# A cross-attention kernel: the row minimum carried through two half passes, its constant added by ScalarE, and three small steps moved

### What does this kernel compute?

```python
def _attention(x, src, dist, bias, Wq, Wk, Wv, Wo, Wth, bth, Wto, bto):
    q = jnp.einsum('bfd,dnh->bfnh', x, Wq) * H ** (-0.5)
    k = jnp.einsum('btd,dnh->btnh', src, Wk)
    v = jnp.einsum('btd,dnh->btnh', src, Wv)
    hbias = jax.nn.relu(dist[..., None] @ Wth + bth)
    qs_bias = (hbias @ Wto + bto)[..., 0]
    logits = jnp.einsum('btnh,bfnh->bnft', k, q)
    logits = logits + bias + qs_bias[:, None]
    w = jax.nn.softmax(logits, axis=-1)
    out = jnp.einsum('bnft,btnh->bfnh', w, v)
    return jnp.einsum('bfnh,nhd->bfd', out, Wo)
for i in range(L):
    x = x + _attention(_norm(x), src, dist, bias, ...)
    x = x + jax.nn.relu(_norm(x) @ Wf1[i] + bf1[i]) @ Wf2[i] + bf2[i]
```

### What was edited?

The second half's pass begins its minimum with the first half's result in place of a large constant, so that its result is the minimum of both; `tops` has two buffers. The instruction that took the lesser of the two minima is gone from VectorE; the constant is added by a ScalarE instruction of 128 x 1 elements ahead of the exponential, which waits for it. The copies of the transposed rows (slots 2, 6 and 20) go from VectorE to ScalarE. The moments of the next query rows are taken in slot 3 in place of 9, their root in slot 4 in place of 11, and the rows are normalised in slot 6 in place of 13.

```diff
--- before.py
+++ after.py
@@ -41,11 +41,11 @@
 
 
 SMALL = {
-    FIRST: {0: "v", 2: "v", 4: "v", 5: "a", 7: "a", 8: "v", 9: "a", 11: "a", 12: "v", 13: "a", 15: "a"},
-    MID: {0: "v", 1: "v", 2: "v", 3: "v", 4: "v", 5: "a", 6: "v", 7: "a", 8: "v", 9: "a", 10: "a",
+    FIRST: {0: "v", 2: "a", 4: "v", 5: "a", 7: "a", 8: "v", 9: "a", 11: "a", 12: "v", 13: "a", 15: "a"},
+    MID: {0: "v", 1: "v", 2: "a", 3: "v", 4: "v", 5: "a", 6: "a", 7: "a", 8: "v", 9: "a", 10: "a",
           11: "a", 12: "v", 13: "a", 14: "v", 15: "a"},
-    LAST: {0: "v", 1: "v", 3: "v", 5: "a", 6: "v", 7: "a", 9: "a", 10: "a", 11: "a", 13: "a", 14: "v",
-           15: "a", 17: "v", 19: "v", 20: "v", 21: "a", 22: "v"},
+    LAST: {0: "v", 1: "v", 3: "v", 5: "a", 6: "a", 7: "a", 9: "a", 10: "a", 11: "a", 13: "a", 14: "v",
+           15: "a", 17: "v", 19: "v", 20: "a", 21: "a", 22: "v"},
 }
 QUERY_SLOTS = (4, 8, 12, 0)
 LAST_SLOTS = 23
@@ -98,7 +98,7 @@
         x_all = sbuf(top, "x_all", [128, B, D])
         ident = sbuf(top, "ident", [128, 128])
         ones = sbuf(top, "ones", [128, 128])
-        half = sbuf(top, "half", [128, 3])
+        half = sbuf(top, "half", [128, 4])
         stats = sbuf(top, "stats", [128, B, 6])
         moments = sbuf(top, "moments", [128, B, 2])
         dev = sbuf(top, "dev", [128, B])
@@ -151,7 +151,7 @@
     wf1 = sbuf(mem, "wf1", [128, FILT])
     wf2 = sbuf(mem, "wf2", [128, FC, 128])
     bf2 = sbuf(mem, "bf2", [1, 128])
-    tops = sbuf(mem, "tops", [128, 2])
+    tops = sbuf(mem, "tops", [128, 2, 2])
     negmax = sbuf(mem, "negmax", [128, 2])
     sums = sbuf(mem, "sums", [128, NH])
     rsum = sbuf(mem, "rsum", [128, NH])
@@ -323,7 +323,7 @@
                     diagonal(0, n)
                 root(0, 1)
             for j in range(NH):
-                if j == 11 and s + 1 < STEPS - 1:
+                if j == 4 and s + 1 < STEPS - 1:
                     root(0, s + 2)
                 if j == 0 and kind != FIRST:
                     add_pair(s - 1, 5)
@@ -433,7 +433,7 @@
                 pe.wait_ge(w_score_in, 16 * ((s + 1) // B))
             if j == 4:
 
-                pe.wait_ge(small_out_v, small_count(kind, s, 2, "v"))
+                pe.wait_ge(small_out_a, small_count(kind, s, 2, "a"))
             for i in range(4):
                 mm = pe.matmul(ps_m[:, i * 128:(i + 1) * 128], w_score[:, 4 * group + i, :], x_t[:, :],
                                start=True, stop=True)
@@ -458,7 +458,7 @@
             elif j in (10, 21):
 
                 pe.wait_ge(ffn_in, 48 * ((s - 1 + (j == 21)) // B + 1))
-                pe.wait_ge(small_out_v, small_count(kind, s, 6 if j == 10 else 20, "v"))
+                pe.wait_ge(small_out_a, small_count(kind, s, 6 if j == 10 else 20, "a"))
                 for c in range(FC):
                     mm = pe.matmul(ps_m[:, c * 128:(c + 1) * 128], wf1[:, c * 128:(c + 1) * 128], f_t[:, :],
                                    start=True, stop=True)
@@ -529,6 +529,8 @@
                     ins = act.activation(hid_t[:, c * 128:(c + 1) * 128], ps_m[:, c * 128:(c + 1) * 128],
                                          ACT.Relu, bias=bf1_t[:, lo + c:lo + c + 1])
                 ins.then_inc(small_out_a, 1)
+            elif j in (2, 6, 20):
+                act.activation((x_t if j == 2 else f_t)[:, :], ps_m[:, 0:128], ACT.Copy).then_inc(small_out_a, 1)
             else:
                 scaled_pair(kind, s, j)
 
@@ -552,6 +554,9 @@
                     act.activation(mix_t[:, :], ps_u[:, 0:256], ACT.Copy).then_inc(mix_out, 1)
                 if j < NH:
 
+                    act.wait_ge(taken, at(s, 2 * NH, 2 * j + 2))
+                    act.activation(negmax[:, j % 2:j % 2 + 1], tops[:, j % 2, 1:2], ACT.Identity,
+                                   bias=half[:, 3:4]).then_inc(max_ready, 1)
                     act.wait_ge(max_ready, at(s, NH, j + 1))
                     act.activation(probs[:, j % 2, :], probs[:, j % 2, :], ACT.Exp, scale=-1.0,
                                    bias=negmax[:, j % 2:j % 2 + 1], accum_out=sums[:, j:j + 1]).then_inc(exp_ready, 1)
@@ -628,22 +633,22 @@
             elif s or j >= 2:
                 dve.wait_ge(lower_part, at(s, NH, j - 1))
             dve.wait_ge(scored, at(s, 2 * NH, 2 * j + 1 + h))
-            if h == 0 and (s or j):
-
-                dve.wait_ge(max_ready, at(s, NH, j))
+            if h and (s or j >= 2):
+
+                dve.wait_ge(max_ready, at(s, NH, j - 1))
+            if h:
+                dve.wait_ge(taken, at(s, 2 * NH, 2 * j + 1))
             if h == 0 and j == 0 and s:
                 dve.wait_ge(bias_added, at(s, UNITS, 0))
             src = ps_g if kind_of(s) == LAST and h else ps_s
             dve.memset(pace[:, h:h + 1], 0.0)
             dve.tensor_tensor_reduce(probs[:, j % 2, lo:lo + T // 2], src[:, 0:T // 2], bias[:, par, lo:lo + T // 2],
-                                     -1.0 / Q_UP, HIGH, ALU.add, ALU.min, tops[:, h:h + 1]).then_inc(taken, 1)
+                                     -1.0 / Q_UP, tops[:, j % 2, 0:1] if h else HIGH, ALU.add, ALU.min,
+                                     tops[:, j % 2, h:h + 1]).then_inc(taken, 1)
 
         def take(kind, s, j):
 
-            if j in (2, 6, 20):
-                dve.wait_ge(small, small_count(kind, s, j))
-                dve.tensor_copy((x_t if j == 2 else f_t)[:, :], ps_m[:, 0:128]).then_inc(small_out_v, 1)
-            elif j in (14, 22):
+            if j in (14, 22):
                 dve.wait_ge(small, small_count(kind, s, j))
                 dve.tensor_tensor(x_all[:, (s + (3 if j == 14 else 0)) % B, :],
                                   ps_m[:, 0:128], x_mid[:, :], ALU.add).then_inc(small_out_v, 1)
@@ -670,19 +675,16 @@
                     if more:
                         add_unit(kind, s, par, 2 * j)
                     negative_maximum(s, par, j, 1, T // 2)
-                    dve.wait_ge(taken, at(s, 2 * NH, 2 * j + 2))
-                    dve.tensor_scalar(negmax[:, j % 2:j % 2 + 1], tops[:, 0:1], tops[:, 1:2], PROB_UP,
-                                      ALU.min, ALU.add).then_inc(max_ready, 1)
                 if more:
                     add_unit(kind, s, par, 2 * j + 1)
                 if kind == FIRST and j == 0:
                     moments_of(0, x_all[:, 1, :])
-                if j == 9 and s + 1 < STEPS - 1:
+                if j == 3 and s + 1 < STEPS - 1:
                     moments_of(0, x_all[:, (s + 2) % B, :])
                 if kind == FIRST and j == 1:
                     dve.wait_ge(sd_ready[0], 1)
                     normalise(0, x_all[:, 1, :], x_n, xn_ready)
-                if j == 13 and s + 1 < STEPS - 1:
+                if j == 6 and s + 1 < STEPS - 1:
                     dve.wait_ge(sd_ready[0], s + 2)
                     normalise(0, x_all[:, (s + 2) % B, :], x_n, xn_ready)
                 if kind != FIRST and j == 5:
@@ -818,7 +820,8 @@
             pool.memset(half[:, 0:1], 0.5).then_inc(consts, 1)
             pool.memset(half[:, 1:2], -0.5).then_inc(consts, 1)
             pool.memset(half[:, 2:3], Q_UP).then_inc(consts, 1)
-            pool.wait_ge(consts, 5)
+            pool.memset(half[:, 3:4], PROB_UP).then_inc(consts, 1)
+            pool.wait_ge(consts, 6)
             pool.affine_select(out=ident[:, :], in_=ident[:, :], compare_op=ALU.not_equal, fill=1.0, base=0,
                                pattern=[[-1, 128]], channel_multiplier=1).then_inc(consts, 1)
             pool.wait_ge(gw_in, 16 * (3 + L))
@@ -850,7 +853,7 @@
 
         @block.tensor
         def _(pe):
-            pe.wait_ge(consts, 6)
+            pe.wait_ge(consts, 7)
             for n, (what, i, w, c) in enumerate(fills):
                 if n >= 8:
                     emptied(pe, n - 8)
```

### What did one profiled run look like?

How to read it: one execution, slowest core, us unless ns; L and a number is a source line. 1 busy time by engine, 2 the same in 40 slices (tenths; PEclk the granted TensorE clock), 3 DMA queues, 4 the chain that set the end, 5 groups by cost and what they waited for, 6 DMA issues and landing times. The chain is left out here.

```text
span 2197.2 us, 34414 instructions
## 1 busy us (share of the span) xinstructions
PE 1962.5 (89%) x12305; PEld 1295.9 (59%) x12305; DVE 1938.9 (88%) x2911; ACT 1777.6 (81%) x1721; POOL 1778.8 (81%) x1025
## 2 busy tenths in 40 slices
PE   3769899999999999999999999989998999987779
PEld 3745555565656565655655565656565656655567
DVE  6989999999999999999999999999999999842541
ACT  5879888998989898988998898989898889742343
POOL 3438989999999889998999899989899898996200
PEclk8679999999999999999999999999999999998789
DMA  6739898999999989989898989999898989886300
GB/s 209 275 108 172 153 185 165 182 167 196 173 183 182 173 174 162 188 168 185 161 195 159 189 164 182 168 179 185 171 193 161 187 140 175 154 163 116 87 1 6
DMA packets 1100894, 359.03 MB, mean 163 GB/s; under 512 B 1075310, under 2 KB 1087284, under 8 KB 1092404
## 3 DMA queue, kind: packets, MB, share of 16 engines
q1 hardware_dynamic: 1096316, 356.61, 81.9%
q10 hardware_dynamic: 4408, 0.22, 0.1%
HBM read 75.47 MB, written 12.85 MB: 40 GB/s over the span
## 5 line engine op out<-in xcount | busy, mean ns | idle before, releaser
L503 ACT ACTIVATE unit<-side,gw_all 128x2048 f32<-128x2048 f32 x480 | 1003.1, 2090 | 169.1 <-DVE ps_g L600 165.9
L293 POOL TENSOR_TENSOR part<-probs,part 128x1024 f16<-128x1024 f32 x512 | 1111.3, 2192 | 20.7 <-DMA probs_t<-part 1.7
L600 DVE SCALAR_TENSOR_TENSOR ps_g<-unit,gw_all,ps_g 128x1536 f32<-128x1536 f32 x450 | 937.0, 2082 | 0.0
L404 PE MATMUL ps_u<-probs_t,ctx_h 128*128 128x256 f16 x6144 | 759.6, 274 | 47.8 <-DMA probs_t<-part 47.6
L381 PE MATMUL ps_s<-ctx_t,q_t 128*128 128x512 f16 x2976 | 730.2, 382 | 62.7 <-DVE tops L638 60.4
L404 PEld LDWEIGHTS ps_u<-probs_t,ctx_h 128*128 128x128 f16 x6144 | 598.8, 98 | 239.2 <-issue 78.7
L638 DVE CUSTOM_DVE_ANT_0 probs<-ps_s,bias 128x1024 f32<-128x1024 f32 x496 | 605.2, 1220 | 32.8 <-issue 24.7
L284 POOL CAST part<-probs 128x2048 f16<-128x2048 f32 x256 | 484.4, 1892 | 123.0 <-ACT probs L556 119.2
L381 PEld LDWEIGHTS ps_s<-ctx_t,q_t 128*128 128x128 f16 x2976 | 271.6, 98 | 475.2 <-DVE tops L638 179.0
L556 ACT ACTIVATE probs<-probs,negmax 128x2048 f32<-128x2048 f32 x256 | 510.3, 1993 | 39.1 <-DVE negmax L674 38.9
L417 PE MATMUL ps_g<-unit,diag 128*128 128x512 f32 x450 | 232.4, 598 | 10.7 <-DVE ps_g L600 10.7
(11 more groups left out here) (199 smaller groups left out, 1405.8 us busy)
## 6 DMA issues: line engine op xcount, KB each, us to landing
side<-in_fside_BxSxS SPq DMA_DIRECT2D x16, 1024.0 KB, 7.4
mask<-in_mask_Bx1x1xS_ff SPq DMA_DIRECT2D x16, 1024.0 KB, 6.7
ctx_h<-ctx_parts SPq DMA_DIRECT2D x15, 1024.0 KB, 6.4
probs_t<-part SPq DMA_TRANSPOSE x512, 4.5
ctx_parts<-ctx_h SPq DMA_DIRECT2D x4, 1024.0 KB, 6.6
score_weights<-w_score SPq DMA_DIRECT2D x4, 1024.0 KB, 4.4
value_weights<-w_value SPq DMA_DIRECT2D x4, 1024.0 KB, 4.8
w<-in_L_ffn_w SPq DMA_DIRECT2D x16, 256.0 KB
```

What stands on the lines that cost most here:

```text
L293: pool.tensor_tensor(part[:, j % 2, 1, lo:hi], probs[:, j % 2, lo:hi], part[:, j % 2, 0, lo:hi], ALU.subtract).then_inc(done, 1)
L404: mm = pe.matmul(out, ctx_h[:, of % 2, c_part, k, :], probs_t[:, pair % 2, p_part, k, :, :].rearrange("p h f -> p (h f)"), start=k == 0 an ...
L503: act.activation(unit[:, m % 2, :], side[:, lo:lo + T], ACT.Relu, scale=gw(to, k), bias=gw(to, K + k)).then_inc(unit_ready, 1)
L600: dve.scalar_tensor_tensor(out=bias[:, 1 - par, :] if m == K - 1 else ps_g[:, 0:hi], in0=unit[:, m % 2, 0:hi], scalar=gw(s + 1, 2 * K + m) ...
```

### How fast was the old version?

| | |
|---|---|
| measured time, median of three | 2204.45 us (2194.79 to 2207.74) |
| the profiled execution's own time | 2199.02 us |
| its span | 2197.2 us |
| VectorE (DVE) busy | 1938.9 us, 88% |
| TensorE (PE) busy | 1962.5 us, 89% |
| ScalarE (ACT) busy | 1777.6 us, 81% |
| GpSimd (POOL) busy | 1778.8 us, 81% |
| the 16 DMA engines, hardware queue q1 | 81.9% |

### What was predicted before the run?

VectorE sets the pace, busy 7.10 us a head; afterwards four coupled engines do. About 6.9 us plus 0.21 of waits gives 7.1, 0.2 us a head less, about 52 us over 256 heads: 2152 us, range 2118 to 2188 us.

### Faster or slower?

Change in run time: -0.86%.

The changed kernel took 2180.54 us (median of six, 2177.62 to 2187.50) against 2201.91 us for the kernel before (six runs), a ratio of 0.9914 with a 95% interval of 0.9893 to 0.9934. It is faster, by about 21 us in place of the 52 us forecast, and the range of 2118 to 2188 us held it near its upper end. The profiled execution's own time was 2180.28 us.

What follows compares the result with a forecast made beforehand.

Steps and rivals of the forecast that it cites:

- the 84 us that it took off VectorE: Over 256 heads, VectorE's busy time falls from 7.10 to about 6.77 us a head, worth 84 us by itself.
- the smaller term: Query rows normalised in slot 6 instead of 13: 1.28 us a step, 0.08 us a head off VectorE.
- the larger one: Second score pass carrying the minimum: its last instruction leaves VectorE, 0.215 us a head.
- 9 us of the forecast: Transposed rows' copies leaving VectorE: two of 0.283 us a step, 0.035 us a head.
- ScalarE's new work would fit into its waiting: ScalarE rises to at most 6.96 us a head, held by its 0.67 us a head of waiting for VectorE.
- VectorE's loss to waits unchanged at 0.21 us a head: VectorE loses 0.21 us a head to waits while leading; the same loss on 6.9 gives 7.1 us.
- the forecast's own way to the other side: ScalarE's waits for units do not shrink; its 0.4 us a head adds to the period: about 2222 us; slower, chance 0.06.
- the coupling would eat 32 of 84 us: Four engines between 6.74 and 6.96 us a head pace each other, leaving about 52 of VectorE's 84 us.

### Why the direction was right and the gain too large

**The main cause of what was measured is the move of the query rows.** With that move alone the kernel took 2173.61 us, about 30 us less than before (0.9874). With the carried minimum and ScalarE's constant alone it took 2207.67 us, no less than before (1.0019). The forecast had them the other way about: of the 84 us that it took off VectorE, 55 came from the minimum's last instruction (0.215 us for each of 256 heads) and about 20 from the rows. That the whole came out faster is owed to the smaller term; for the larger one the right direction is luck. The copies of the transposed rows, 9 us of the forecast, were not moved by themselves, and no run shows what they were worth.

**The query rows: right mechanism, undersized.** The forecast read from 1.63 against 0.35 us that something held the normalisation up in slot 13, and priced its removal at 1.28 us a step. What held it up is GpSimd. In 11 of the 14 steps with both the normalisation was issued 0.14 to 0.17 us after a GpSimd subtraction had begun, took 2.05 us, and ended with it. In the other three it came in the last 0.24 us of a subtraction and took 0.35 us. In slot 6 of the kernel with the rows alone GpSimd is idle at that moment in all but one of the steps, and within 0.10 us of its end in that one, and the instruction takes 0.35 us every time. The Trainium skill, "SBUF — State Buffer", section "Who interferes with whom", says that VectorE and GpSimd share a port pair under an exclusive lock, and that a `tensor_scalar` of VectorE in a two-port mode waits for the whole of a GpSimd instruction that came first; this trace agrees, with 2.05 against 0.35 us. The move gave more than the 1.28 us a step: a head went from 7.333 to 7.227 us on average, which is 1.7 us a step. Slots 13 and 9 became 2.14 us shorter and slots 6 and 3 1.02 us longer, and slots 4 and 12, where VectorE's own work is as before, 0.59 us shorter. VectorE's busy time gave 1.5 of the 1.7 us; some 0.4 of it lies in another instruction that GpSimd holds up, the addition of a step's first hidden unit to the mask from which the sum starts (3.34 us before, 2.93 with the rows alone).

**The minimum: the step that failed is that ScalarE's new work would fit into its waiting, with VectorE's loss to waits unchanged at 0.21 us a head.** The forecast set 0.4 us a head of new work against 0.67 us a head of waiting and found room. Room there was: ScalarE's waits for a unit to be added fell from 138 to 62 us in 1500. But VectorE's loss to waits grew from 0.218 to 0.326 us a head. The new instruction does not fall into a wait. VectorE's old instruction ran while ScalarE still made a hidden unit, so that its result lay ready when the exponential's turn came. ScalarE's instruction can only run after that unit, and the exponential then waits for its result: 2.31 us from the unit's start to the exponential's in one slot, in place of 2.00. Averaged over the steps, the exponential came 0.67 us later in its slot (5.84 to 6.51 us), and with it GpSimd's two parts (14.93 to 15.46 us).

How the later exponential costs time is read from the traces and was not tried by itself. With the rows moved, an instruction ahead of the exponential made a step 1.35 us longer, and the added time lies in three of its 16 slots. In slot 0 (0.42 us) VectorE adds the first hidden unit of the next bias to the mask, both out of SBUF. In each of 14 steps of both traces this addition ended 2.15 us after the GpSimd instruction that was running at its start, and with GpSimd's copy of the exponential into the first f16 part coming later it took 3.39 us in place of 2.93. In slot 12 (0.43 us) TensorE waited 0.46 us, in place of nothing, for ScalarE to copy the previous pair's product out of PSUM. In slot 4 (0.56 us) VectorE waited longer for TensorE's scores, 1.43 us in place of 0.87; how the delay comes there stays open. The transposed parts as a whole do not carry the cost: with that instruction TensorE waited 20.3 us in 1500 for them, and 20.3 without; in the whole change 28.6 us, and 32.0 with the instruction behind the exponential.

That the place of the instruction costs and not chiefly its duration is shown three ways. With the constant left out and nothing in its place the changed kernel took 2160.28 us, 20 us less. With the same instruction put behind the exponential it took 2165.94 us: 14.6 of the 20 us are the delay, 5.7 are ScalarE's load. And with the rows moved and only such an instruction added ahead of the exponential, VectorE working as before, it took 2189.44 us where the rows alone took 2173.61; these 16 us hold ScalarE's load for it as well. So the forecast's own way to the other side, that ScalarE's new time would add to the period, was right in kind for the minimum by itself. Its 2222 us did not come since of the 0.4 us a head only about 0.08 reached the period (20 us over 256 heads), the rest going into ScalarE's waits after all, and since the rows gave more than they were priced at.

**VectorE's saving was itself half of what was counted.** The forecast took 0.33 us a head off VectorE's busy time in all; in the whole change it fell by 0.178 (7.115 to 6.937). With the minimum alone it fell by 0.107 us a head, not 0.215. The second score pass, which reads its first minimum from SBUF, takes 59 ns more than the first (1281 against 1222 ns); the rows, still in slot 13, were held up a little longer (2240 ns median in place of 2053), 10 ns a head; and the remaining 0.04 us is overlap: added up one by one, VectorE's instructions fell by 0.146 us a head, but fewer of them overlapped their neighbours. The forecast gave the pass with an operand in place of a constant no price at all.

**What the saving is worth without ScalarE's part stays partly open.** With no constant anywhere, the whole change, copies included, is 13 us faster than the rows alone (2160.28 against 2173.61). VectorE's busy time differs by 0.112 us a head there, 27 us over 240 heads, so half of it came back as waits even with the exponential at its old place in the slot (5.86 us). The forecast's guess that the coupling would eat 32 of 84 us had the right sense. Which wait gives this half back was not tried; TensorE's wait for transposed parts is the one that stands out, 2.26 us a step against 1.70 with the rows alone.

### What carries over to other kernels?

Ask of a moved instruction not only whether the new engine has idle time, but whether it ran beside something before and stands in a chain after: 0.21 us that ran beside ScalarE's unit became 0.31 us between that unit and the exponential, and with the minimum moved alone nothing was left of what VectorE had saved. Ask too what the later work then collides with: here GpSimd's copy came later and held up another VectorE instruction. Where one instruction takes several times what its twin of the same size takes, look at what GpSimd does at that moment; moving it and its moments to other slots was worth 30 us here. And test the parts of a change one by one: this one would have been at least as fast with one of its parts alone.

### What did the runs show of the hardware?

- A VectorE normalisation of 128x128 from SBUF to SBUF, issued just after a GpSimd subtraction had begun, took 2.05 us in place of 0.35 and ended 0.08 us behind it. In the changed kernel, where GpSimd's work comes later in the slot, the feed-forward rows in slot 5 began to be caught too: a mean of 462 ns in place of 346.
- VectorE's addition of a hidden unit to the mask (128x2048, both out of SBUF) ended 2.15 us after the GpSimd instruction that was running at its start, in each of 14 steps of the kernel before; it took 3.0 to 4.0 us accordingly. In the one step of the changed kernel in which none was running it took 2.35 us.
- A score pass with a minimum from SBUF as its start took 1281 ns, with a constant 1222.
- A ScalarE instruction of 128x1 elements with a bias from SBUF took 285 ns. The Trainium skill, "ScalarE: Activation LUTs", section "What ACT_TABLE_LOAD costs", gives about 280 ns and 0.833 ns for each element of a row for an instruction with such a bias; the trace agrees, with 285 ns at one element. From its start to that of the exponential that waits for it the trace has 0.31 us.
